# Seven node groups instead of six, with the carries added group by group, between the two layers of a graph network

**Trace summary.** How to read it: one execution, slowest core, us unless ns; L and a number is a source line. 1 busy time by engine, 2 the same in 40 slices (tenths; PEclk the granted TensorE clock), 3 DMA queues, 4 the chain that set the end, 5 groups by cost and what they waited for, 6 DMA issues and landing times. The chain is left out here.

```text
span 1101.5 us, 22583 instructions
## 1 busy us (share of the span) xinstructions
PE 999.3 (91%) x8560; PEld 987.7 (90%) x8560; DVE 960.7 (87%) x1396; ACT 770.0 (70%) x637; POOL 801.2 (73%) x863
## 2 busy tenths in 40 slices
PE   3999999999999999995679999999999999999950
PEld 3989999999999999985569999999999999999950
DVE  9989999999999999987649999989899999999852
ACT  6888889888988888886153676767566666666620
POOL 6777777777777777775727777777777777777755
PEclk9999999999999999997559999999999999999965
DMA  7344444444444443542122333333333232323222
GB/s 207 77 123 139 126 139 125 138 125 140 123 135 128 121 142 104 159 113 69 29 40 68 87 95 87 95 86 94 86 81 99 75 103 69 105 75 95 48 76 32
DMA packets 73442, 111.63 MB, mean 101 GB/s; under 512 B 29246, under 2 KB 62910, under 8 KB 73404
## 3 DMA queue, kind: packets, MB, share of 16 engines
q1 hardware_dynamic: 46588, 90.64, 23.8%
q0 software_dynamic: 26816, 20.50, 13.0%
HBM read 69.42 MB, written 41.65 MB: 101 GB/s over the span
## 5 line engine op out<-in xcount | busy, mean ns | idle before, releaser
L1165 PE MATMUL banks<-parts,onehot 128*128 128x240 f32 x8300 | 956.2, 277 | 32.2 <-ACT parts L520 20.1
L1165 PEld LDWEIGHTS banks<-parts,onehot 128*128 128x128 f32 x8300 | 949.1, 191 | 36.2 <-issue 20.3
L455 POOL DMA_INDIRECT attr<-table_d,src_i x390 | 368.6, 945 | 136.6 <-issue 118.5
L455 POOL DMA_INDIRECT gat<-table_d,src_i x392 | 371.1, 947 | 125.9 <-issue 119.1
L850 DVE TENSOR_SCALAR onehot<-keyraw,level 128x2052 fp32r<-128x2052 f16 x156 | 363.7, 2332 | 9.3 <-DVE attr L910 6.8
L897 DVE COPY_PREDICATED banks<-mine,banks 128x192 f32<-128x192 uint8 (+2 forms) x624 | 264.6, 424 | 42.8 <-PE banks L1165 18.9
L572 ACT COPY rows<-state 128x1488 f32<-128x1488 f32 x50 | 147.7, 2953 | 127.4 <-DVE state L857 118.6
L533 ACT ACTIVATE gap<-keyraw,below 128x2052 f16<-128x2052 f16 x104 | 208.6, 2005 | 2.8 <-DVE same L948 0.4
L538 ACT ACTIVATE onehot<-gap 128x2052 fp32r<-128x2052 f16 x104 | 199.5, 1918 | 1.7
L582 ACT ACTIVATE msg<-attr 128x1488 f32<-128x1488 f32 (+1 forms) x38 | 94.5, 2488 | 65.0 <-DMA attr<-table_d,src_i 58.2
L857 DVE TENSOR_TENSOR_SCAN state<-banks,msg 128x512 f32<-128x512 f32 x114 | 131.1, 1205 | 1.3
(11 more groups left out here) (154 smaller groups left out, 270.4 us busy)
## 6 DMA issues: line engine op xcount, KB each, us to landing
scan_d<-rows SPq DMA_DIRECT2D x50, 744.0 KB, 3.3
keyraw<-key_d SPq DMA_DIRECT2D x52, 513.0 KB
attr<-in_edge_attr_dram SPq DMA_DIRECT2D x24, 744.0 KB, 4.5
gat<-table_d,src_i POOLq DMA_INDIRECT x392, 2.4
attr<-table_d,src_i POOLq DMA_INDIRECT x390, 2.4
scan_d<-rows SPq DMA_DIRECT2D x2, 600.0 KB, 2.9
val<-scan_d,end_i POOLq DMA_INDIRECT x50, 2.4
attr<-in_edge_attr_dram SPq DMA_DIRECT2D x1, 651.0 KB, 5.2
```

The costliest lines, as they stand in the source:

```text
L455: nc.gpsimd.indirect_dma_start(out=place, out_offset=None, in_=table_d[L].ap(), in_offset=bass.IndirectOffsetOnAxis(ap=src_i[:, of:of + 1] ...
L1165: last_one = nc.tensor.matmul(ps_gat[j % 2][:, o, 0:Z * D], onehot[s][:, h, q * P:(q + 1) * P], parts[:, n, h:A:H, :], start=(h == 0 and o ...
```

**Starting point.**

- time, median of 3 runs: 1102.45 us (1102.04 to 1102.57)
- the profiled execution: its own time, its span: 1103.44 us, 1101.5 us
- busy: TensorE, VectorE, ScalarE, GpSimd: 999.3, 960.7, 770.0, 801.2 us
- indirect gathers of `val`, 25 per layer: 48.5 us busy, mean 969 ns
- one-hot on VectorE, 128x2052: mean 2332 ns
- carry matmuls, 100: 21.8 us, mean 414 ns

**Reference program.**

```python
h = jnp.maximum(_layernorm(x), 0.0)
m = relu(h[src] + edge_attr)
x = x + (1.0 + eps) * h + segment_sum(m, dst)              # layer 0
h = jnp.maximum(_layernorm(x), 0.0)
phi = h @ phi_w.T + phi_b
e = (h[dst] - h[src]) @ theta_w.T + theta_b + phi[src]
out = segment_max(e, dst)
x = x + where(isneginf(out), 0.0, out)                     # layer 1
```

**Change tried.** The nodes go in seven groups instead of six: tiles 21 to 24 first, then four groups of four from tile 0, then three and two tiles. The carries of a group lie in a part of a PSUM bank (`FIX`: bank and place); VectorE waits until the last matmul into that bank is done and adds the carries of one group at a time at the head of the group's own work. The first of the three one-hots stays ahead of the groups, the others follow the first and the second group's normalisation. ScalarE takes the root of the next group right after the copy of the transposed tiles, ahead of the table copies. The transposed tiles of a group take one bank instead of two.

```diff
--- before.py
+++ after.py
@@ -63,8 +63,12 @@
     EXTRA = 2
 
     FIRST = [(0, 3 * Z), (3 * Z, A)]
-    NODES = [(h * Z, (h + 1) * Z) for h in range(H - 1)] + [(A - Z, A - 2), (A - 2, A)]
-    FB = 10
+
+    PART = 4
+    assert A == 25
+    NODES = [(21, 25), (0, 4), (4, 8), (8, 12), (12, 16), (16, 19), (19, 21)]
+
+    FIX = [(2, 0), (2, 4), (3, 0), (3, 4), (6, 0), (6, 4), (6, 7)]
     CENTRE = N // 2
     assert N - CENTRE <= 2048
     HALF = COLS // 2
@@ -107,8 +111,8 @@
 
         atab = val
         nstat = sb("nstat", [P, 4, A])
-        hT = [attr[0][0:65].rearrange("p t f -> p (t f)")[:, g * Z * P:(g + 1) * Z * P] for g in range(2)]
-        assert 2 * Z * P <= T * D
+        hT = [attr[0][0:65].rearrange("p t f -> p (t f)")[:, g * PART * P:(g + 1) * PART * P] for g in range(2)]
+        assert 2 * PART * P <= T * D
 
         msg_b, keep_b = (val[:].rearrange("p a f -> p (a f)")[:, n * D * (TB + 1):(n + 1) * D * (TB + 1)] for n in range(2))
         assert 2 * (TB + 1) <= A
@@ -156,8 +160,7 @@
         ps_attr = banks[:, 5:7, :].rearrange("p b c -> p (b c)")[:, 0:(G + EXTRA) * D].rearrange("p (t f) -> p t f", f=D)
         ps_row = ps_small = banks[:, 7, :]
 
-        ps_fix = banks[:, 0:4, :]
-        ps_hT = [banks[:, 2 * u:2 * u + 2, :].rearrange("p b c -> p (b c)") for u in range(2)]
+        ps_hT = [banks[:, u, :] for u in range(2)]
         ps_tab = [banks[:, 4 + u, :] for u in range(2)]
 
         src_in = sem("src_in")
@@ -743,27 +746,27 @@
                 root(len(FIRST) + g + 1, *NODES[g])
 
 
-            assert len(NODES) == 6
-            for g in range(3):
-                root_of(g)
+            assert len(NODES) == 7
+            root_of(0)
+            for g in range(4):
                 copy_transposed(g)
+                root_of(g + 1)
                 copy_table(g)
                 copy_own(g)
                 if g:
                     cast_rest(g - 1)
-            root_of(3)
-            copy_transposed(3)
-            root_of(4)
-            copy_table(3)
             copy_transposed(4)
             root_of(5)
-            copy_own(3)
+            copy_table(4)
+            root_of(6)
             copy_transposed(5)
-            copy_table(4)
             copy_own(4)
+            copy_transposed(6)
             copy_table(5)
             copy_own(5)
-            for g in range(2, 6):
+            copy_table(6)
+            copy_own(6)
+            for g in range(3, 7):
                 cast_rest(g)
             act.wait_ge(keep_set, 2)
             for s in range(2):
@@ -1082,10 +1085,14 @@
                 dve.wait_ge(carry_mm, L + 1)
                 nc.vector.tensor_copy(carry[:, 0:D], ps_small[:, 0:D]).then_inc(carry_ready, 1)
 
-            def fix(a, b):
-                n = b - a
-                o = a % FB * (D + 1)
-                return ps_fix[:, a // FB, o:o + n * (D + 1)].rearrange("p (a f) -> p a f", a=n)
+            def bank_full(g):
+
+                return max(n + 1 for n in range(len(NODES)) if FIX[n][0] == FIX[g][0])
+
+            def fix(g):
+                n = NODES[g][1] - NODES[g][0]
+                bank, o = FIX[g][0], FIX[g][1] * (D + 1)
+                return banks[:, bank, o:o + n * (D + 1)].rearrange("p (a f) -> p a f", a=n)
 
             dve.wait_ge(cum_mm, 1)
             step(nc.vector.tensor_tensor(has[:], cum[:], ps_row[:, 0:A], ALU.subtract))
@@ -1097,20 +1104,20 @@
             step(nc.vector.scalar_tensor_tensor(xin[:], hid[:], eps_t[:], xin[:], ALU.mult, ALU.add))
             dve.wait_ge(w_in, 64)
             nc.vector.tensor_tensor(wcat[0:D, 0:D], wcat[0:D, 0:D], wcat[0:D, D:2 * D], ALU.subtract)
-            for a in range(0, A, FB):
-                b = min(a + FB, A)
-                onehot_of(1, 0, 0, 0, [h for h in range(DH) if h * FB == a])
-                dve.wait_ge(fix_mm, a // FB + 1)
-                step(nc.vector.tensor_tensor(xin[:, a:b, :], xin[:, a:b, :], fix(a, b)[:, :, 0:D], ALU.add))
+            onehot_of(1, 0, 0, 0, [0])
             for g, (a, b) in enumerate(NODES):
+                dve.wait_ge(fix_mm, bank_full(g))
+                step(nc.vector.tensor_tensor(xin[:, a:b, :], xin[:, a:b, :], fix(g)[:, :, 0:D], ALU.add))
                 dve.wait_ge(ends_in[0][g], 16 * (b - a))
                 v = val[:, a:b, :]
                 step(nc.vector.tensor_tensor(v, v, over_features(has[:, a:b], b - a), ALU.mult))
                 step(nc.vector.tensor_tensor(xin[:, a:b, :], xin[:, a:b, :], v, ALU.add))
                 layernorm_relu(g + 3, a, b).then_inc(hid_ready, 1)
-                if g in (1, 2, 3):
+                if g in (0, 1):
+                    onehot_of(1, 0, 0, 0, [g + 1])
+                if g in (1, 2, 3, 4):
                     take_rest(1, g - 1, cen, *NODES[g - 1])
-            for g in range(3, len(NODES)):
+            for g in range(4, len(NODES)):
                 take_rest(1, g, cen, *NODES[g])
 
             dve.wait_ge(tab_read, len(NODES))
@@ -1129,8 +1136,8 @@
             spread_has()
             for g, (a, b) in enumerate(NODES):
                 n = b - a
-                v, c, f, ps = val[:, a:b, :], cen[:, a:b, :], fixpen[:, a:b], fix(a, b)
-                dve.wait_ge(fix_mm, -(-A // FB) + a // FB + 1)
+                v, c, f, ps = val[:, a:b, :], cen[:, a:b, :], fixpen[:, a:b], fix(g)
+                dve.wait_ge(fix_mm, len(NODES) + bank_full(g))
                 step(nc.vector.tensor_scalar(f, ps[:, :, D], BIG, -BIG, ALU.mult, ALU.add))
                 step(nc.vector.tensor_tensor(c, ps[:, :, 0:D], f.unsqueeze(2).to_broadcast([P, n, D]), ALU.add))
                 dve.wait_ge(ends_in[1][g], 16 * (b - a))
@@ -1188,12 +1195,12 @@
                 nc.tensor.transpose(ps_small[:, 0:D], carryT[:, 0:P], ident[0:D, 0:D]).then_inc(carry_mm, 1)
                 pe.wait_ge(carry_ready, L + 1)
                 pe.wait_ge(fixsel_made, 1)
-                for a in range(A):
-                    o = (a % FB) * (D + 1)
-                    last_one = nc.tensor.matmul(ps_fix[:, a // FB, o:o + D + 1], fixsel[:, a * P:(a + 1) * P], carry[:],
-                                                start=True, stop=True)
-                    if (a + 1) % FB == 0 or a == A - 1:
-                        last_one.then_inc(fix_mm, 1)
+                for g, (a0, a1) in enumerate(NODES):
+                    for a in range(a0, a1):
+                        bank, o = FIX[g][0], (FIX[g][1] + a - a0) * (D + 1)
+                        last_one = nc.tensor.matmul(banks[:, bank, o:o + D + 1], fixsel[:, a * P:(a + 1) * P], carry[:],
+                                                    start=True, stop=True)
+                    last_one.then_inc(fix_mm, 1)
 
             layer(0)
 
@@ -1222,13 +1229,13 @@
                                                 start=True, stop=True)
                 last_one.then_inc(tab_mm, 1)
 
-            for g in range(4):
+            for g in range(5):
                 transpose_hid(g)
                 multiply_weights(g)
-            transpose_hid(4)
             transpose_hid(5)
-            multiply_weights(4)
+            transpose_hid(6)
             multiply_weights(5)
+            multiply_weights(6)
             layer(1)
             stitch(1)
```

**Estimate beforehand.** The prediction took the chain from the carries to the new table, between the layers, as the bound. Layer 1 starting 4.0 us earlier and 0.5 us at the end gave 1102.45 - 4.0 - 0.5, about 1097.9 us, range 1096.0 to 1100.4.

**Outcome.** Faster: a run takes 0.68% less time than it did.

| | before | after |
|---|---|---|
| time, median | 1102.38 us | 1094.78 us |
| lowest to highest | 1102.04 to 1102.57 us | 1094.54 to 1094.96 us |
| profiled execution: its time, its span | 1103.44, 1101.5 us | 1094.85, 1093.1 us |

The ratio is 0.9932, 95% interval 0.9919 to 0.9944: 7.6 us faster by the medians. The two spans differ by 8.4 us, because the profiled execution of before was about 1 us above its median.

A forecast was written before the change was run, and what follows sets the result against it.

The forecast's parts named there:

- first group starts earlier: Between the layers, the first group's own work was to start at about 526.2 instead of 533.65, 7.4 us earlier.
- two one-hots move into the loop: In VectorE's loop over the groups, two one-hots of about 2.3 us each were to take back 4.7 us.
- waits for the roots: VectorE's waits for ScalarE's root, three of 3.2 us and one of 1.2, fall to about 0.45 each, saving some 9 us.
- added instructions and new waits in the loop: One more group, seven carry adds instead of three, and about 1 us of rests waiting for casts cost together 7 us.
- from the last normalisation to layer 1: One more small group in the last copies before layer 1 was to cost 0.5 us.
- the last store: At the kernel's end, the ragged tile no longer stored last: one store instead of two issues, perhaps 0.5 us less.
- The stretch is bound by the chain from the carries to the new table: Between the layers nothing runs beside this chain, so its gain or loss shows in full; layer 1 about 4.0 us earlier.
- The other side, 1106 us: Seven groups' transposes and products queue on TensorE and ScalarE; roots wait again, loop gives back 8 us; slower given 0.03.

**Why the prediction had the direction and the causes, and not the size.**

The kernel became 7.6 us faster (1102.38 to 1094.78 us), where 4.5 us and 1097.9 us were forecast, with a range that ended at 1096.0. The stretch in question lies between the two layers; it is counted here from VectorE's copy of `trail`, which opens it, to layer 1's first matmul.

**The main cause** is the place of the root in ScalarE's order. In the kernel before, the root of a group's layer norm stood behind the table copies and casts of the groups before, and VectorE waited about 3.2 us for it three times. With the roots put back behind the copies in the changed kernel, the time rose by 5.3 us to 1100.08. With the roots alone moved ahead in the kernel before, it fell by 4.9 us to 1097.61. The second cause is the early start: with all carries added up front again and the one-hots between them, the changed kernel took 1098.47 us, 3.7 more. The carry adds and the one-hots were moved together, so their shares are not shown apart. The seven groups by themselves cost 1.1 us (1103.59 us with both undone, against a median of 1102.52 in 21 runs of the kernel before). From there the roots alone take off 5.1 us and the early start alone 3.5.

The forecast's terms, against the two traces (layer 1's start, counted from the copy of `trail`). The forecast's terms add up to 4.7 us, which it rounded to 4.5:

| term | forecast, us | traces, us |
|---|---|---|
| first group starts earlier | -7.4 | -7.9 |
| two one-hots move into the loop | +4.7 | +4.7 |
| waits for the roots | -9 | -8.9 |
| added instructions and new waits in the loop | +7 | +4.6 |
| from the last normalisation to layer 1 | +0.5 | -0.1 |
| the last store | -0.5 | 0.0 |

- *The stretch is bound by the chain from the carries to the new table, so what it gains shows in full.* Right: layer 1 started 7.5 us earlier, and the median fell by 7.6.
- *The root's wait falls from 3.2 to about 0.45 us.* Right: 0.45 once and 0.36 six times, 2.6 us in sum instead of 11.5.
- *The added work in the loop costs 7 us.* This is the step that failed: it took 4.6 us, which are what is left of the loop's change when the other terms are taken off. Six of the seven carry adds lie in the loop and take about 0.38 us each with four tiles, less with three and two, 2.1 us in all; the new wait of a rest (the second part of the split table) for its cast, which the forecast put at about 1 us, was 0.65. The remaining 1.9 us are left for one more group's nine instructions. The forecast took 0.2 to 0.3 us as the fixed cost of an instruction; the rows have 0.26, 0.31, 0.36 and 0.41 us for 96, 144, 192 and 240 elements, a straight line that leaves 0.16 us, and about 0.03 us lie between two dependent ones, 0.19 together. The loop has fifteen more instructions, the six adds and these nine: at 0.19 us each, with 1.0 us for the elements of the six adds by the same line and the wait of 0.65, an estimate is 4.6 us again. With the forecast's own 0.2 to 0.3 us and its 1 us of waits the same sum gives 5.0 to 6.6, so its 7 was more than its own parts. Busy VectorE time in the whole stretch rose by only 1.9 us, from 29.71 to 31.63. This term is 2.4 of the 3.1 us by which the forecast missed; the first group, 0.5 us earlier than forecast, is most of the rest.
- *One more small group at the end costs 0.5 us.* Wrong: from the last normalisation's start to layer 1 it took 4.71 us before and 4.63 after, as the products and copies behind it were of a three-tile and a two-tile group both times.
- *One store less at the end gives 0.5 us.* Wrong: one issue of 0.37 us replaced two of 0.80 in all, and the span ended 5.8 us after that issue instead of 4.5. From the last gather to the end it was 9.40 to 9.51 us in six traces, with the ragged tile first or last. This term and the one before it were wrong by about the same amount in opposite directions, so the sum did not suffer; that was luck.
- *The other side, 1106 us, if the loop gives back 8 us to a new queue on TensorE and ScalarE.* It did not come. A form of that queue exists, though: with the roots alone moved ahead, six groups of up to five tiles gave back 3.6 us as waits of the rests, and with the carries up front the seven groups' rests waited 1.9 us more. In the changed kernel the two one-hots stand ahead of the first rest, and that rest waits for nothing; with the carries up front it waited 1.42 us.

The times follow the waits as long as the number of groups is the same. With six groups, VectorE waited for roots, casts and carries 15.9 us in the stretch before the change and 10.3 with the roots alone moved, 5.6 less, and the time fell by 4.9. With seven groups it waited 14.9 us with both steps undone, 11.6 with the roots put back, 8.6 with the carries up front, and 6.0 in the changed kernel: 8.9 us less from first to last, and the time fell by 8.8. Between six and seven groups the waits alone do not give the order: the seven groups alone wait 1.0 us less than the kernel before and take 1.1 us more, with 13 more VectorE instructions and 2.0 us more of busy VectorE time (31.67 instead of 29.71).

The Trainium skill, page "VectorE: DVE Perf Modes", section "The TRN2 errata — SBUF-src ops pay a fixed extra latency per instruction", gives the duration of an fp32 `tensor_tensor` add as (N+151)/0.96 ns, measured there at 512 and 2048 elements. An estimate by that formula is 0.357 us for 192 and 0.407 us for 240 elements. The traces agree with it: 0.36 and 0.41 us.

The Trainium skill, page "Perfetto Trace Analysis", section "Optimization Strategy", says that the same gap repeating on the engine that should be saturated can mean that there is not enough SBUF or PSUM for the next tile. Here it meant something else: the gap of 3.2 us went to 0.37 us and less when only the order on ScalarE changed, with the same buffers.

**What to carry to other kernels.**

When one engine waits again and again for a tiny instruction of another, look at what stands ahead of that instruction in the other engine's order: here moving it gained 4.9 to 5.3 us, and resizing the groups by itself lost 1.1. Then ask where the wait goes next, and look for independent work of about that length to put there. Before adding a term for more and smaller instructions, read two sizes of the same operation from the trace, take the fixed cost from the line through them, and multiply it by a count of the added instructions.

**What the runs showed of the hardware.**

The granted clock of TensorE stayed at 0.50, the lower of its two levels (1.2 GHz), over the whole stretch between the layers, both with 30.03 us of matmuls in 48.99 us and with 30.21 in 41.45. In the profile of the kernel before it had fallen from 1.00 between 512 and 513 us, within a stretch from 508 to 515 us in which TensorE ran no matmul. It stayed at 0.50 even while the 50 carry matmuls ran without a gap (10.50 us busy of the 10.50 from 521.50 to 532.00). Packing the same matmuls into less time did not bring the clock back there. It came back within layer 1, while that layer's one-hot matmuls ran back to back: between 573.30 and 573.80 before, 5.5 to 6.0 us after the layer's first matmul, and between 563.40 and 563.90 in the changed kernel, 3.4 to 3.9 us after it. Whether the shorter stretch is the reason that it came sooner was not tested; from layer 1's first matmul to the last gather the two traces differ by 0.6 us (524.22 and 523.59).
